# Leaving out the drain of the Pool engine's own DMA queue at the end of each block of a fused transformer kernel

## What was changed

```diff
                          (carry[:], io["carry"].rearrange("p (e t) -> p e t", e=E)), (region[:], io["region"]),
                          (pad[:], io["pad"]), (dest[:], io["dest"])]
-                with nc.Block() as block:
+                with nc.Block(no_gpsimd_drain=True) as block:
                     @block.sync
...
                                  (wk[:], io["a_wk"]), (wv[:], io["a_wv"])]
-                        with nc.Block() as block:
+                        with nc.Block(no_gpsimd_drain=True) as block:
                             @block.sync
...
                 step_in, pads_known, pads_in, links = N("step_in"), N("pads_known"), N("pads_in"), N("plan_step")
-                with nc.Block() as block:
+                with nc.Block(no_gpsimd_drain=True) as block:
                     @block.tensor
...
                 out_turn = N("out_turn")
-                with nc.Block() as block:
+                with nc.Block(no_gpsimd_drain=True) as block:
                     @block.tensor
...
                 src = by_token.rearrange("(k t p) d -> p k t d", k=2, p=P)
-                with nc.Block() as block:
+                with nc.Block(no_gpsimd_drain=True) as block:
                     @block.sync
```

## What the kernel has to compute

```python
def _L0_ffn_ref(x, Wr, Wg, Wu, Wd):            # 8 experts, the best 2 of each token
    xt = x.reshape(T, Dd)
    scores = jax.nn.softmax(jnp.einsum('td,ed->te', xt, Wr), axis=-1)
    k_scores, k_ids = jax.lax.top_k(scores, K)
    ...
    h = jax.nn.relu(g) * u
    out_e = jnp.einsum('etf,edf->etd', h, Wd)
    out = jnp.einsum('te,etd->td', combine, out_e)
...
x = x + _L0_attn_a_ref(_layernorm(x), wq, wk_down, wv_down, wk_up, wv_up, wo)
x = x + _L0_ffn_ref(_layernorm(x), Wr, Wg, Wu, Wd)
x = x + _L0_attn_b_ref(_layernorm(x), wq, wk, wv, wo)
x = x + _L0_ffn_ref(_layernorm(x), Wr, Wg, Wu, Wd)
```

## Baseline

| what | value |
|---|---|
| median of 3 runs (lowest to highest) | 1373.3 us (1372.27 to 1377.19) |
| profiled execution's own time, and its span | 1365.88 us, 1363.9 us |
| busy: PE, DVE, ACT, POOL | 1109.5 us (81%), 802.1 us (59%), 446.2 us (33%), 420.7 us (31%) |
| granted TensorE clock, mean over the span | 0.919 |
| attention b to second expert stage: end of Pool's last scatter to the first new DMA issue | 1103.83 to 1112.22 us: 8.39 us |
| second expert stage to combine: the same | 1329.45 to 1336.97 us: 7.52 us |

### Its profile

The page is one execution under the profiler, slowest core; times in us unless marked ns, Lnnn a source line. Parts: engine busy times, 40 slices in busy tenths (PEclk is TensorE's granted clock), DMA queues, the critical chain, the costliest instruction groups (busy, mean ns, idle before and its releaser), DMA issues. The chain is left out here.

```text
span 1363.9 us, 24649 instructions
## 1 busy us (share of the span) xinstructions
PE 1109.5 (81%) x7498; PEld 875.5 (64%) x7498; DVE 802.1 (59%) x2543; ACT 446.2 (33%) x1009; POOL 420.7 (31%) x530
## 2 busy tenths in 40 slices
PE   1789999999998249999963889998889229999980
PEld 1456666666666139999951666776667219999970
DVE  2655675675573436666646457575655536666655
ACT  0043334333334025555530221111221015555540
POOL 0032424433432313333321124322442223333330
PEclk9699999999999569999986999999999659999995
DMA  4233123123220011111104221222211011111116
GB/s 120 66 83 76 43 65 91 52 63 93 59 51 8 28 42 47 44 47 47 47 19 109 73 55 36 67 74 66 63 47 32 18 42 44 47 45 47 48 29 185
DMA packets 84666, 79.01 MB, mean 58 GB/s; under 512 B 17747, under 2 KB 62306, under 8 KB 84544
## 3 DMA queue, kind: packets, MB, share of 16 engines
q1 hardware_dynamic: 71680, 58.49, 17.8%
q0 software_dynamic: 8640, 16.87, 3.7%
q10 hardware_dynamic: 4224, 2.10, 0.5%
HBM read 28.57 MB, written 21.05 MB: 36 GB/s over the span
## 5 line engine op out<-in xcount | busy, mean ns | idle before, releaser
L1164 POOL DMA_INDIRECT by_token<-sb_y_out,sb_to_row x142 | 139.4, 982 | 310.4 <-DVE sb_y_out L1156 301.8
L480 PE MATMUL ps_yb<-sb_ident 128*128 128x128 f32 x896 | 121.5, 282 | 26.5 <-ACT sb_y_sum_b L651 21.8
L480 PEld LDWEIGHTS ps_yb<-sb_ident 128*128 128x128 f32 x896 | 108.1, 193 | 36.6 <-issue 21.7
L1141 DVE TENSOR_TENSOR sb_h_lo<-ps_eh,sb_h_hi 128x512 fp32r<-128x512 f32 x142 | 98.3, 692 | 50.2 <-ACT sb_h_hi L1124 50.0
L480 PE MATMUL ps_ya<-sb_ident 128*128 128x128 f32 x752 | 105.1, 284 | 9.5 <-ACT sb_y_sum_a L643 4.7
L1147 DVE SCALAR_TENSOR_TENSOR sb_h<-ps_eg,sb_up 128x512 f32<-128x512 f32 x142 | 98.2, 692 | 23.6 <-PE ps_eg L1103 5.5
L480 PEld LDWEIGHTS ps_ya<-sb_ident 128*128 128x128 f32 x752 | 93.9, 195 | 22.0 <-DVE sb_q_lo_a L728 10.9
L884 POOL DMA_INDIRECT gathered<-sb_rows_b,sb_at_row_b x64 | 62.6, 977 | 136.7 <-DVEq L825 119.6
L1110 PEld LDWEIGHTS ps_ey<-sb_w_down,sb_h_hi 128*128 128x128 f32 x568 | 87.3, 189 | 14.5 <-issue 3.4
L1091 PE MATMUL ps_eh<-sb_ident,sb_h 128*128 128x128 f32 x568 | 92.8, 286 | 2.7 <-DVE sb_h L1147 2.7
L1110 PE MATMUL ps_ey<-sb_w_down,sb_h_hi 128*128 x568 | 91.7, 284 | 2.7 <-DVE sb_y_out L1156 2.7
(11 more groups left out here) (316 smaller groups left out, 2562.1 us busy)
## 6 DMA issues: line engine op xcount, KB each, us to landing
sb_xg<-gathered SPq DMA_DIRECT2D x142, 64.5 KB, 1.9
sb_q_stack_a<-sb_q_hi_a SPq DMA_DIRECT2D x64, 128.0 KB, 2.4
sb_w_raw_a<-in_w_ffn SPq DMA_DIRECT2D x24, 256.0 KB, 2.8
sb_q_stack_a<-sb_q_lo_a SPq DMA_DIRECT2D x32, 128.0 KB, 2.4
sb_parts_b<-by_token SPq DMA_DIRECT2D x16, 256.0 KB, 3.4
sb_q_stack_b<-sb_q_hi_b SPq DMA_DIRECT2D x32, 128.0 KB, 2.4
sb_q_stack_b<-sb_q_lo_b SPq DMA_DIRECT2D x32, 128.0 KB, 2.4
sb_parts_out<-by_token SPq DMA_DIRECT2D x16, 256.0 KB, 4.8
```

The lines of the kernel that those rows point to most:

```text
L480: pe.matmul(ps_y[:, 0:P], ident[:], ident[:], start=True, stop=True, skip_group_check=True)
L1141: dve.tensor_tensor(h_lo[:, k, :], ps_h[:], h_hi[:, k, :].bitcast(F32), ALU.subtract).then_inc(hl_done, 1)
L1164: pool.indirect_dma_start(by_token, bass.IndirectOffsetOnAxis(ap=to_row[:, k:k + 1], axis=0), y[:, k, :], None, bounds_check=2 * TOKENS - ...
```

## Timing with the edit

The edit saved 1.3% of the run time.

The kernel takes 1354.44 us, the median of 6 runs (1349.95 to 1360.15); the kernel before, run beside it, 1373.92 us (6 runs, 1365.33 to 1377.19). The ratio is 0.9871 with a 95% interval of 0.9843 to 0.9899, so 17.7 us less, between 13.9 and 21.6 us (the two medians lie 19.5 us apart). The profiled execution took 1353.16 us for a span of 1351.4 us, with a mean granted clock of 0.917.

The account below looks back on a forecast made before the run. The prediction took four block-end gaps, where all engines wait for Pool, to be on the path setting the end; drains of some 5.6 us, 22 us in all, nearly all saved, gave 1351 us, range 1345 to 1361 us.

Parts of the forecast that it names:

- The four gaps, in which all engines wait for Pool: Ends of the two attention and two expert blocks: these gaps were claimed to lie on the path setting the end.
- What remains of a gap: At those four ends: landing 1.58 us, meeting 0.32 us, register load about 1 us where present; drain some 5.6 us, 22 us in all.
- Load, weight preparation and combine give nothing: At the other three block ends: no gain claimed from the flag, since Pool drains there beside others' work.
- Earlier starts bring no new collision: Behind the four ends: stages starting earlier were claimed to meet no new collision, the queues being empty at those points.
- The rival: At the gaps: slow landing of last writes or entry into next block's code; time stays about 1371 us; within 0.5%: chance 0.07.
- Nearly all of the 22 us shows in the time: Whole kernel: nearly all of the 22 us of drains was claimed to come off the time, giving 1351 us.

Follow-up runs that it names:

- pause for drain: Changed kernel, all seven flags kept, plus a chain of seven Pool copies behind the waits at the four ends: 1371.52 us, ratio 0.9983 to the kernel before.

## Review

### Why the prediction held, and where its sizes were off

The main cause is that at four block ends every engine stood still while Pool drained its own DMA queue, about 5.9 us each time, and the flag `no_gpsimd_drain` removes that. Over the four gaps of the kernel before, 32.13 us in all, no engine has more than 0.01 us of busy time. What the flag leaves out, and what stays, is read from the runs. With one drain put back by hand at the end of the second expert stage, in a kernel that has the flag everywhere, the gap there is 7.38 us instead of 1.66 us, near the 7.52 us of the kernel before. With the flag Pool still waited for its last scatter (1.32 and 1.49 us until the first of the copies in pause for drain), and the meeting of the engines stayed (DVE idle for 0.39 us at the end of weight preparation, 0.32 us in the kernel before). With the flag at these four ends alone the time was 0.9890 of the kernel before (0.9835 to 0.9945), within the intervals the same as the 0.9871 (0.9843 to 0.9899) with all seven; with it at the other three alone 1.0013 (0.9986 to 1.0039); at the two expert ends alone 0.9931, about half. With copies on Pool instead of the drain, 4.7 us a time, the gaps came back to 27.4 of 32.1 us and the time to 1371.5 us, 0.9983 of the kernel before.

- *The four gaps, in which all engines wait for Pool, are on the path that sets the end.* Holds. They fell from 32.1 to 8.1 us, and with other gaps in their place the time rose again.
- *What remains of a gap is the landing (1.58 us), the meeting (0.32 us) and about 1 us of register load where there is one; the drain is some 5.6 us, 22 us in all.* Right in kind, a little short in size: the gaps fell by 6.29, 5.88, 6.03 and 5.86 us, 24.1 us. Landing of the last scatter and meeting of the engines together took 1.66 to 1.70 us and not 1.90. Where the copies stood in the drain's place, the first began 1.32 us (expert stage) and 1.49 us (attention) after the last scatter, so the landing was under the 1.58 us assumed. The two stages that begin with a register load (SP reads a row number before its first DMA) show 0.65 to 0.70 us more here, and 0.95 us with the flag at four ends; that the load is this time is not shown by itself.
- *Load, weight preparation and combine give nothing.* Holds. The reason given, that Pool drains there beside others' work, is shown for combine only in so far as a drain of 5.93 us fits into its 26 us. For weight preparation it was not needed: a drain put there by hand, which Pool could begin only behind the last copies, cost nothing, and Pool had issued no DMA until then.
- *Earlier starts bring no new collision, since the queues are empty at those points.* Holds for the empty queues: in the four gaps of the kernel before, the last transfers were under way in the first 1.2 us (DMA share 0.02 to 0.19), and behind that the share was 0.00 in all four.
- *The rival: the gap is slow landing of the last writes or the way into the next block's code, and the time stays at about 1371 us.* Falls: both are still there and take 1.7 us with the meeting. (Why 1371 us, and not the 1373.3 us of the kernel before, the prediction does not say.)
- *Nearly all of the 22 us shows in the time, 1351 us.* Within its range of 1345 to 1361 us, but not settled to the last microseconds. The time fell to 1354.4 us, by 17.7 us (13.9 to 21.6), less than the gaps' 24.1 us. The step of the prediction that no row of it supported is that the stages behind would take as long as before. A kernel with the same four short gaps, and two drains where nobody waits for them, gained 23.2 us (19.5 to 26.9). So most of the difference between gaps and time can be scatter: attention a, which runs ahead of the first changed gap, took from 458.4 to 464.1 us in eight profiled executions of the same instructions there, with TensorE busy for 389.4 to 394.2 us at a mean granted clock of 0.93 to 0.92. That it is scatter is not shown: with the flag at four ends alone the time fell by 15.1 us (7.5 to 22.6) for 23.5 us of gaps, and at the two expert ends by 9.5 us (6.3 to 12.8) for 12.3 us. That 1351 us came within 3.4 us of the measured time is in part luck: the drain was taken 2 us too small over the four ends, and with the full 24.1 us the sum would have given 1349 us.

What stays open is a part in attention b. It took 394.1 to 395.3 us in the four of the eight profiled kernels with a short gap ahead of it, and 388.7 to 393.9 us in the four with a long one: no overlap, means 3.8 us apart, but one execution each, and the nearest two 0.2 us apart. That the longer rest itself makes it quicker is not shown: with the copies in the drain's place, which keep the rest long, it took 393.9 us.

### What to carry to other kernels

Look at the end of each block or stage for a stretch without rows behind the last DMA that Pool issued; what exceeds the landing (1.3 to 1.6 us here) and the meeting of the engines (0.3 to 0.4 us) can be the drain. Leaving it out and putting it back showed here that it was. It could go here, where explicit waits cover all that Pool issued. Count only ends at which Pool arrives last and has issued DMAs since its last drain; the others paid nothing here (ratio 1.0013 with the flag at those three alone). Take such a gain from the gaps of a trace, and expect the time of single executions to scatter by more than one of them: here 1364 to 1381 us for the same program.

### What the runs showed of the hardware

- A drain of Pool took 5.94 us about 2 us after the last scatter and 5.93 us about 15 us after it, when it had long landed (in that trace these scatters landed within 5.5 us of their issue): it is not a wait for these transfers. The price did not grow with how much had been issued since the last drain. Behind 64 scatters a gap was 8.04 to 8.64 us with a drain and 2.34 to 2.66 us without. Behind 71 it was 7.51 to 7.58 us against 1.65 to 1.71 us. Behind 135, where the drain of the stage ahead had been left out, it was 8.17 us at the end of an attention stage and 7.38 us at the end of an expert stage.
- Without a DMA of Pool since the last drain it was nearly free: 0.1 us for the second of two in a row (a gap of 7.49 us against 7.38 us with one), and nothing seen for one on a queue not yet used (DVE idle for 0.40 us against 0.39 us).
- A drain is thus costed from the gap of the trace and not by its name: 5.9 us with Pool's queue in use, 0.1 us or nothing without.
- An indirect DMA kept Pool busy for 0.96 to 0.98 us in the median. In the kernel before the page lists 8640 packets and 16.87 MB on a queue of its own, q0 of the kind software_dynamic, which is 32 packets for each of Pool's 270 scatters. The queue q10 moved 2.10 MB, as much as ScalarE's 8 stores of 256 KB, and q1, which is left for SP, 58.49 MB.
- The granted clock of TensorE had two levels in every trace here, 0.50 and 1.00 of full speed, and over a whole execution a mean of 0.907 to 0.924.
